# Value matmuls of an attention tile: high part first, low part last

## The diff under test

In every key tile the matmuls of the high part are issued for all four query tiles first (eight matmuls, each bank two in a row), after a wait for the high part (`p_full`). The wait for the low part stands behind them, and the four matmuls with the low part, one per bank, come last. The waits for the banks in key tile 0 stay ahead of the first matmul of each bank. The number of matmuls, their operands and the counts of `o_done` and `p_used` are the same.

```diff
             def weigh(t, n):
 
-                pe.wait_ge(p_lo, n * NT + t + 3)
+                pe.wait_ge(p_full, n * NT + t + 1)
+                part = [[prob[:, t % 4, a, qt * P:(qt + 1) * P] for qt in range(QT)] for a in range(2)]
                 for qt in range(QT):
                     if t == 0:
                         if qt < 3:
                             pe.wait_ge(o_norm, n * 3 + qt + 1)
                         else:
                             pe.wait_ge(o_norm3, n + 1)
-                    hi = prob[:, t % 4, 0, qt * P:(qt + 1) * P]
-                    lo = prob[:, t % 4, 1, qt * P:(qt + 1) * P]
-                    pe.matmul(ps[:, qt, 0:VC], hi, vhi_t[:, t, :], start=(t == 0), stop=False)
-                    pe.matmul(ps[:, qt, 0:C], hi, vlo_t[:, t, :], start=False, stop=False)
-                    last = pe.matmul(ps[:, qt, 0:VC], lo, vhi_t[:, t, :], start=False, stop=(t == NT - 1))
+                    pe.matmul(ps[:, qt, 0:VC], part[0][qt], vhi_t[:, t, :], start=(t == 0), stop=False)
+                    pe.matmul(ps[:, qt, 0:C], part[0][qt], vlo_t[:, t, :], start=False, stop=False)
+                pe.wait_ge(p_lo, n * NT + t + 3)
+                for qt in range(QT):
+                    last = pe.matmul(ps[:, qt, 0:VC], part[1][qt], vhi_t[:, t, :], start=False, stop=(t == NT - 1))
                     if t == NT - 1:
                         last.then_inc(o_done, 1)
                     elif qt == QT - 1:
                         last.then_inc(p_used, 1)
```

## The computation

```python
# x: (4, 256, 64, 64), n = 4096 positions per image, q and k have 32 channels, v has 256
xf = x.reshape(b, c, n)
q = jnp.einsum('oc,bcn->bon', wq, xf) + bq[None, :, None]
k = jnp.einsum('oc,bcn->bon', wk, xf) + bk[None, :, None]
v = jnp.einsum('oc,bcn->bon', wv, xf) + bv[None, :, None]
scores = jnp.einsum('bdi,bdj->bij', q, k)
attn = jax.nn.softmax(scores, axis=-1)
out = jnp.einsum('bcj,bij->bci', v, attn)
return out.reshape(b, c, h, w) + x
...
# second layer: 3x3 convolutions, a spectral branch, channel attention,
# upsampling and a 1x1 convolution
```

## Baseline

| what | value |
|---|---|
| median of 3 runs | 3269.44 us |
| time of the profiled execution | 3264.62 us |
| its span | 3262.8 us |
| granted TensorE clock, mean | 0.986 |
| TensorE matmuls busy | 3181.4 us (98%) |
| VectorE busy | 1938.4 us (59%) |
| ScalarE busy | 1680.0 us (51%) |
| L351, L352, L353, value matmuls | 4096 each, 1160.7, 1153.1 and 1157.2 us busy |
| L351 to L353 in the chain that ended last | 45% of the span |

### Profiler output for the unedited kernel

How to read it: one execution, slowest core, us unless ns; L and a number is a source line. 1 busy time by engine, 2 the same in 40 slices (tenths; PEclk the granted TensorE clock), 3 DMA queues, 4 the chain that set the end, 5 groups by cost and what they waited for, 6 DMA issues and landing times.

```text
span 3262.8 us, 58830 instructions
## 1 busy us (share of the span) xinstructions
PE 3181.4 (98%) x20620; PEld 2860.8 (88%) x20620; DVE 1938.4 (59%) x3151; ACT 1680.0 (51%) x2970; POOL 210.1 (6%) x164
## 2 busy tenths in 40 slices
PE   7999999999899999999989999999998999999998
PEld 6999999887799999988779999998877999999887
DVE  6777775225677777522577777752257777775224
ACT  5555556334555555633455555563345555555334
POOL 4000000002200000000120000000022000000001
PEclk9999999999999999999999999999999999999999
DMA  2000000001100000000110000000021000000001
GB/s 87 1 0 0 0 0 18 4 0 43 62 1 0 0 0 0 22 0 0 57 48 1 0 0 0 0 22 0 0 69 36 1 0 0 0 0 22 0 0 52
DMA packets 19176, 44.66 MB, mean 14 GB/s; under 512 B 1664, under 2 KB 1664, under 8 KB 18560
## 3 DMA queue, kind: packets, MB, share of 16 engines
q1 hardware_dynamic: 19072, 43.36, 3.8%
HBM read 26.58 MB, written 16.78 MB: 13 GB/s over the span
## 4 chain that ended last, share of the span: by engine, by line
PE 91%; DVE 3%; issue 2%; ACT 2%; DMA 1%; DVEq 0%; SPq 0%; ACTq 0%; POOL 0%; POOLq 0%
PE ps L351 15%; PE ps L353 15%; PE ps L352 15%; PE ps L263 10%; PE ps L265 9%; PE ps L264 9%; PE ps L275 8%; PE ps L282 6%; PE ps L269 1%; DMA out<-stage 1%; DVE mx L845 1%; PE ps L393 1%; PE ps L288 0%; ACT qk L638 0%; DVE ring L820 0%
## 5 line engine op out<-in xcount | busy, mean ns | idle before, releaser
L820 DVE TENSOR_TENSOR ring<-ps,ring 128x512 fp32r<-128x512 f32 (+3 forms) x1108 | 759.6, 686 | 800.2 <-ACT ps L671 585.7
L351 PE MATMUL ps<-vhi,ring 128*128 128x258 f32 x4096 | 1160.7, 283 | 0.2
L353 PE MATMUL ps<-vhi,ring 128*128 128x258 f32 x4096 | 1157.2, 283 | 0.0
L352 PE MATMUL ps<-vlo,ring 128*128 128x256 f32 x4096 | 1153.1, 282 | 0.0
L670 ACT ACTIVATE ring<-ps 128x512 fp32r<-128x512 f32 x1024 | 612.8, 598 | 844.4 <-PE ps L275 844.4
L352 PEld LDWEIGHTS ps<-vlo,ring 128*128 128x128 f32 x4096 | 775.9, 189 | 44.8
L351 PEld LDWEIGHTS ps<-vhi,ring 128*128 128x128 f32 x4096 | 776.8, 190 | 35.9 <-DVE scr L911 6.0
L353 PEld LDWEIGHTS ps<-vhi,ring 128*128 128x128 f32 x4096 | 776.5, 190 | 0.0
L671 ACT ACTIVATE ps<-ps 128x512 f32<-128x512 f32 x1024 | 607.2, 593 | 0.0
L839 DVE TENSOR_REDUCE mx<-ps 128x1 f32<-128x512 f32 x896 | 590.8, 680 | 0.8 <-PE ps L282 0.6
L275 PE MATMUL ps<-qk 128*128 (+1 forms) x1024 | 414.0, 405 | 8.6 <-DVE ring L820 6.2
(11 more groups left out here) (171 smaller groups left out, 3188.2 us busy)
## 6 DMA issues: line engine op xcount, KB each, us to landing
image<-x SPq DMA_DIRECT2D x32, 512.0 KB, 5.3
out<-stage SPq DMA_DIRECT2D x64, 256.0 KB, 4.0
image<-weights SPq DMA_DIRECT2D x4, 1696.0 KB, 7.4
stage<-weights SPq DMA_DIRECT2D x2, 992.0 KB, 6.2
cst<-consts SPq DMA_DIRECT2D x1, 420.5 KB, 7.0
stage<-weights SPq DMA_DIRECT2D x1, 384.0 KB, 3.5
```

The costliest lines, as they stand in the source:

```text
L351: pe.matmul(ps[:, qt, 0:VC], hi, vhi_t[:, t, :], start=(t == 0), stop=False)
L352: pe.matmul(ps[:, qt, 0:C], hi, vlo_t[:, t, :], start=False, stop=False)
L353: last = pe.matmul(ps[:, qt, 0:VC], lo, vhi_t[:, t, :], start=False, stop=(t == NT - 1))
L820: return dve.tensor_tensor(o, a, f(b_), ALU.subtract)
```

## On the chip

Change in run time: +1.0%.

The changed kernel took 3302.48 us (median of 4 runs, 3299.29 to 3308.83) against 3271.31 us of the kernel before (4 runs 3265.26 to 3274.7). The ratio is 1.010 with a 95% interval of 1.0078 to 1.0122: slower by 31 us. Later, beside the experiments, the kernel before was run 17 more times, with a median of 3265.39 us: ten executions at 3263.27 to 3266.1 and seven at 3269.23 to 3275.08. A median of four can fall in either part, so the 31 us are uncertain by some microseconds; the two profiled executions lie 36.9 us apart (spans of 3262.8 and 3299.7 us).

What follows compares the result with a forecast made beforehand. The prediction took TensorE, busy for 98% of the span, to bound the attention. To 3269.4 us it added 26 us for 28 borders at 0.94 us and 3 us for later transposes: 3298 us, range 3285 to 3306.

Steps and rivals of the forecast that it cites:

- Nothing to gain: Inside key tiles: the scores matmul already waits for the same p_lo count, so starting with the high part saves next to nothing.
- Late end of the banks: Key tile 31: query tile 0's last matmul moves from third to ninth, shifting VectorE's whole chain 0.70 us later.
- Early request: Key tile 0 of the next group: eight high matmuls, two per bank instead of three, now ask for all four banks.
- the later transposes: Last group of each of 4 images: the transposes wait 0.70 us longer, 3 us in all.
- the extra wait of each tile: The added wait in every key tile is met on arrival; counted as nothing.
- The way to a time that is not slower: Low matmuls changing banks start 0.108 us apart, not 0.118: 4096 return 41 us, end 3257 us; faster 0.04, within 0.3% 0.07.

Runs made afterwards that it cites:

- run 17: Not a label: the kernel before, unchanged, was run 17 more times beside the experiments, with a median of 3265.39 us.

## Afterwards

### Why the prediction came out, and where it missed

The forecast was 3298 us, 29 us above the kernel before, in a range of 3285 to 3306. Measured were 3302.48 us, 31 us above. The mechanism was right; that the totals come within 2 us is in part luck, as the profiled executions lie 36.9 us apart and some 6 us of that are outside what was summed.

**Main cause.** The change made the kernel slower because the border between two groups of queries got longer. At the end of a group of queries the four PSUM banks are finished closer together and later, because their last matmuls, those with the low part, now come at places 9 to 12 of key tile 31 instead of 3, 6, 9 and 12. VectorE's chain of reciprocals and scalings, which frees the banks for the next group, starts 0.7 us later, and TensorE, which already waited for its end, waits for it three times. The border of two groups, from the first matmul of key tile 31 to the first transpose, grew from 3.38 to 4.32 us, 0.94 us in each of 28. With the old order put back in the last and the first key tile alone, and the new order left in the 30 between, the border is 3.38 us again and the kernel takes 3270.33 us against 3265.39 of the kernel before, a ratio of 1.0009 (0.9996 to 1.0021) where the whole change has 1.010.

**Nothing to gain.** The prediction said that the wait for the low part was already met by the scores matmul ahead of it, so that starting with the high part saves nothing. That held: TensorE's wait for the low part is 6.2 us in four places before and after, and the 30 tiles between two borders take 57.76 us before and 57.81 after.

**Late end of the banks.** It was put at six matmuls, 0.70 us. VectorE's first reciprocal now comes 1.27 us after the start of tile 31 instead of 0.56, 0.71 us later. With the old order put back in key tile 0 alone, so that only this part is left, the border is 4.08 us, 0.70 above the kernel before. The order in which banks finish is what lets VectorE work on one while TensorE fills another. The Trainium skill, "Perfetto Trace Analysis", section "Optimizing Tensor Performance", says that independent groups of matmuls should rotate through the banks so that the evacuation of one overlaps the matmuls of the next; this trace agrees, as the reciprocal of the first bank used to start during matmul 5 of 12, and now starts during matmul 11, after VectorE has been idle for 0.82 us.

**Early request.** In key tile 0 the next group asks for all four banks within its first eight matmuls. The prediction had TensorE go on at the third bank as soon as its scaling ends, and then counted two more matmuls behind that point than before, as the low ones of the first banks are still to come: 2 x 0.12 = 0.24 us. With the old order put back in key tile 31 alone, so that only this part is left, the border is 3.61 us, 0.23 above, and the kernel takes 3277.95 us, a ratio of 1.0032 (1.0018 to 1.0046). The two parts add up: 0.70 + 0.23 against 0.94 of both.

**The sum.** 28 borders at 0.94 us are 26.3 us, and the later transposes in the last group of four images 4 x 0.7 = 2.8 us, together 29 us as forecast. What the sum left at nothing, the extra wait of each tile, is small and has both signs: a full group's period grew by 1.02 us, 0.08 more than the border, and with the change in the 30 inner tiles alone it grew by 0.03; in the eighth group of an image, which has no maxima matmuls, it grew by 0.86 us, 0.08 less than the border. The remaining 0.05 us of a full group are not explained. In all, the groups of the profiled executions lie 27.7 us apart, 1.4 us above the 26.3 of the borders, and with the transposes the attention accounts for 30.5 us.

**What was not foreseen.** The prediction took everything outside the attention as fixed. It isn't: from image to image the stretch that holds the second layer took 385.26, 384.76 and 385.52 us before and 390.65, 388.28 and 384.88 after, 8.3 us in all, of which 2.1 are the later transposes. That leaves 6.2 us which the sum didn't have. In the first of these stretches the changed kernel held the lower of TensorE's two clocks for longer (a granted clock of 0.50 and then 0.64 in two windows of 10 us, where the kernel before had 0.56 and 1.00), and a kernel whose timing up to there was that of the kernel before (old order in the first and the last key tile) did the same and took 390.99 us. This comparison of single executions points to the execution rather than the change as the source of the 4.7 us that this stretch took beyond the later transposes; whether the changed timing makes the longer low clock more likely is open. In the second of the stretches the changed kernel took 3.5 us more although as much of the clock was withheld (the share not granted times the time is 12.0 us in both), which is not explained. With the old order in key tile 0 alone the granted clock fell to half once more, behind the last group of two of four images, and stayed low for longer in the second layer; the kernel took 3303.69 us where its groups and transposes account for 24 us above 3265.39. Its one execution without so much low clock (a mean of 0.985 instead of 0.980 to 0.981) took 3290.85 us, 25 us above.

**The way to a time that is not slower.** It was that matmuls going to another bank each time start 0.108 us apart. They don't: the four low matmuls at the end of key tile 31 take 0.64 us with a last one of 0.28, so they start 0.12 us apart, and between borders the tiles take as long as before.

### What to carry to other kernels

Before splitting a wait, look for an instruction ahead of it on the same engine that waits for the same count: here the scores matmul did, and the split wait had nothing left to give. When several accumulators end in one loop, the order of the last iteration sets when each can be drained and the order of the first sets when each must be free; finish them one by one in the last and ask for them one by one in the first, as the kernel before did; the order in between cost this kernel 0.03 us in a group of 62. To price a change at such a border, read the chain that drains the accumulators and ask whether its consumer already waits: if it does, a later start is paid in full at each border, as the 0.70 us were here.

### What the runs showed of the hardware

After a wait for a bank the second matmul starts 0.22 us after the first (384.73 to 384.95) instead of 0.12: each of the three stops costs 0.10 us more than the wait. In the border only the last of them counts, as TensorE waits again behind the other two, and the kernel before had that one too (380.94 to 381.16).

A wait that is already met costs nearly nothing on TensorE: a second one in 30 of 32 tiles, together with the new order in them, lengthened a full group by 0.03 us, 1 ns a tile, and shortened the eighth group of an image by 0.09. Moving to another bank with every matmul costs nothing that the trace shows either, as those matmuls start 0.12 us apart too.

TensorE's granted clock falls to about half, 1.2 of 2.4 GHz, behind stretches in which TensorE is idle for a part of the time (busy for 6.42 us of 10 in the kernel before, and for 5.97 with the old order in the first and the last key tile). The same idle place does not always bring a fall: with the old order in key tile 0 alone it came behind the last group of an image in two of four images. How long the clock stays low also differs between these two executions, which have the same code in that stretch: 0.56 and then 1.00 in two windows of 10 us of the first, 0.50 and then 0.60 in the second, with 385.26 and 390.99 us from image to image. The Trainium skill, "TensorE: Matmul & The Clock Gate", section "What's actually happening", says that the gate has these two states and that the window in which it looks at TensorE's activity runs freely and isn't reset when a kernel starts. By that rule the same code can meet the low clock for a longer or a shorter time; these two executions, and the spread of the kernel before, 3263.27 to 3275.08 us in 17 runs, fit it, though nothing here shows what set a single fall.
